# Queries made with their features on the partitions, two heads of 256 tokens at a time, and a second bank for the row scores

### What does this kernel compute?

```python
x = x + attn(layernorm(x))      # x: 8 batches x 256 tokens x 256
x = x + ffn(layernorm(x))       # silu(x Wg) * (x Wu), then Wd; inner width 1024
x = x + conv(layernorm(x))      # ((x Wx) conv_w) * D * silu(x Wz), then W_out; inner width 512
x = x + ffn(layernorm(x))       # the same weights again

def attn(x):                    # 16 heads
    q_latent = layernorm(x @ q_a.T) * w + b          # 192 wide
    q_nope = q_latent @ q_b.T                        # 16 heads x 128
    q_rope = rope(q_latent @ q_rope.T)               # 16 heads x 64
    kv_latent, k_rope = split(x @ kv_a.T)            # 64 and 64 wide
    k_nope, v = split(layernorm(kv_latent) @ kv_b.T) # 16 heads x (128 + 128)
    s = [q_nope, q_rope] @ [k_nope, rope(k_rope)].T / sqrt(192)
    return (softmax(s) @ v) @ o.T

def rope(x): return x * cos + concat(-x[32:], x[:32]) * sin
# ffn weights: cubic spline over 2033 control points each
```

### Which lines change?

The query projection swaps its operands: the weights of one head are stationary and the 256 tokens' latents move, so that features come out on the partitions and no transpose follows. A query block is now one pair of heads with all tokens, kept in a ring of six, with the two heads interleaved as the innermost index. Rope's sine products of one half of the rotary features are written by VectorE 32 partitions away, into a buffer whose latent rows are zero, and GpSimd adds all 128 partitions. The split reads this sum from SBUF. Row scores of tokens 0 to 127 and 128 to 255 have a bank each and are issued together, the maxima of a pair go out by one DMA for each half instead of two, and the sums likewise. Work of ScalarE, VectorE and GpSimd in a step is reordered, the bulk loads of the output weight and of x move to ScalarE's queue, the first four queries get four banks, and filler matmuls are added ahead of the first scores and in step 0. The host passes the rope tables transposed. The diff, cut:

```diff
-G4 = 4
 HG = 8
 LEAD = 4
+RING = 6
...
-        QT = pair(attn, "QT", [P, NH, SEQ])
+        QT = pair(attn, "QT", [P, RING, SEQ, 2])
         kT = pair(attn, "kT", [P, 2, SEQ])
-        Qt = one(attn, "Qt", [P, 2, G4, P])
-        rtmp = one(attn, "rtmp", [P, G4, ROPE])
+        Qt = one(attn, "Qt", [P, LEAD, 2, SEQ])
+        turned = one(attn, "turned", [P, LEAD, 2, SEQ])
+        cs_s = one(attn, "cs_s", [P, 2, SEQ])
...
-        S1, ST0, ST1, Q, QTp, F, U, O = (ps[:, i, :] for i in range(8))
-        ST = (ST0, ST1)
+        S1A, ST0, ST1, Q, S1B, F, U, O = (ps[:, i, :] for i in range(8))
+        ST, S1 = (ST0, ST1), (S1A, S1B)
...
             def query(t, dq, bank=Q):
 
-                idx = dq % 8
-                i, g = idx % 2, idx // 2
+                idx = dq % PAIRS
                 if idx == 0:
                     t.need(pe, f_lo, 5, 5 * (dq // 8) + 5)
                 if t.b == 0 and dq in (0, 4):
                     pe.wait_ge(wq_lo, 2 * (dq // 4) + 2)
                     pe.wait_ge(wqr_lo, dq // 4 + 1)
-                t.need(pe, rope_mul, 8, dq if dq >= LEAD or t.b > 0 else dq - 1)
-                rows, heads = slice(i * P, (i + 1) * P), slice(g * G4, (g + 1) * G4)
-                w1h, w1l, w2s, w2l = (a[:, heads, :].rearrange("p h f -> p (h f)") for a in (*Wq1, Wq2s, Wq2l))
-                f32r_matmul3(pe, bank, ql1[0][:, rows], ql1[1][:, rows], w1h, w1l, True, False)
-                pe.matmul(bank, lhsT=ql2[:, rows], rhs=w2s, start=False, stop=False, skip_group_check=True)
-                pe.matmul(bank, lhsT=ql2[:, rows], rhs=w2l, start=False, stop=True,
-                          skip_group_check=True).then_inc(q_full, 1)
-
-            def turn_query(t, dq):
-                t.need(pe, qtok_done, 8, dq + 1)
-                t.need(pe, qT_lo, 8, dq)
-                for j in range(G4):
-                    last = turn(QTp[:, j * P:(j + 1) * P], Qt[:, dq % 2, j, :])
-                last.then_inc(qt_full, 1)
+                if dq >= LEAD or t.b > 0:
+                    t.need(pe, rope_mul, 8, dq)
+                    t.need(pe, qnope_done, 8, dq)
+                for j in range(2):
+                    h, cols = 2 * idx + j, bank[:, j * SEQ:(j + 1) * SEQ]
+                    f32r_matmul3(pe, cols, Wq1[0][:, h, :], Wq1[1][:, h, :], ql1[0][:], ql1[1][:], True, False)
+                    pe.matmul(cols, lhsT=Wq2s[:, h, :], rhs=ql2[:], start=False, stop=False, skip_group_check=True)
+                    last = pe.matmul(cols, lhsT=Wq2l[:, h, :], rhs=ql2[:], start=False, stop=True, skip_group_check=True)
+                last.then_inc(q_full, 1)
 
             def row_scores(n, i):
 
-                b, s = divmod(n, PAIRS)
-                pe.wait_ge(qT_hi, 8 * b + 2 * (s // 2) + i + 1)
-                if s == 0 and i == 0:
+                b, slot = n // PAIRS, n % RING
+                pe.wait_ge(qT_hi, n + 1)
+                if n % PAIRS == 0 and i == 0:
                     pe.wait_ge(f_lo, 5 * b + 4)
-                if 2 * n + i > 0:
-                    pe.wait_ge(max_done, 2 * n + i)
+                if n > 0:
+                    pe.wait_ge(max_done, 2 * n + i - 1)
                 for j in range(2):
-                    last = pe.matmul(S1[:, j * SEQ:(j + 1) * SEQ], lhsT=QT[0][:, 2 * s + j, i * P:(i + 1) * P],
+                    last = pe.matmul(S1[i][:, j * SEQ:(j + 1) * SEQ], lhsT=QT[0][:, slot, i * P:(i + 1) * P, j],
                                      rhs=kT[0][:, b % 2, :], start=True, stop=True)
                 last.then_inc(s1_full, 1)
 
             def key_scores(n, k):
 
-                b, s = divmod(n, PAIRS)
-                pe.wait_ge(qT_lo, 8 * b + 2 * (s // 2) + 2)
-                pe.wait_ge(row_set[n % 2], 64 * (n // 2 + 1))
+                b, slot = n // PAIRS, n % RING
+                pe.wait_ge(qT_lo, n + 1)
+                pe.wait_ge(row_set[n % 2], 32 * (n // 2 + 1))
                 if n > 0:
                     pe.wait_ge(exp_done, 2 * n + k - 1)
-                keys, heads = slice(k * P, (k + 1) * P), slice(2 * s, 2 * s + 2)
-                q_hi, q_lo = (a[:, heads, :].rearrange("p h q -> p (h q)") for a in QT)
+                keys = slice(k * P, (k + 1) * P)
+                q_hi, q_lo = (a[:, slot, :, :].rearrange("p q j -> p (q j)") for a in QT)
                 f32r_matmul3(pe, ST[k], kT[0][:, b % 2, keys], kT[1][:, b % 2, keys], q_hi, q_lo, True, True) \
                     .then_inc(st_full, 1)
...
                 if n + 1 < LAST:
                     row_scores(n + 1, 0)
+                    row_scores(n + 1, 1)
                 if n + LEAD < LAST:
                     query(t, s + LEAD)
-                if n + 1 < LAST:
-                    row_scores(n + 1, 1)
+                if n == 0:
+                    keep_warm(12, O)
...
-                if n + LEAD - 1 < LAST:
-                    turn_query(t, s + LEAD - 1)
...
-                query(t0, q, (Q, U)[q % 2])
-                if q >= 1:
-                    turn_query(t0, q - 1)
+                query(t0, q, (Q, U, ST0, ST1)[q])
+            keep_warm(16, O)
...
-                act.activation(E[:, m % 2, k, :, n % 2, :], ST[k].rearrange("p (j q) -> p j q", j=2), ACT.Exp,
+                act.activation(E[:, m % 2, k, :, n % 2, :], ST[k].rearrange("p (q j) -> p j q", j=2), ACT.Exp,
...
             def q_nope(t, dq, bank=Q):
                 t.need(act, q_full, 8, dq + 1)
-                t.need(act, qt_full, 8, dq - 1)
-                copy(Qt[:, dq % 2, :, 0:KVL], bank.rearrange("p (h f) -> p h f", f=P)[:, :, 0:KVL]) \
-                    .then_inc(qnope_done, 1)
-
-            def q_turned(t, dq):
-                idx = dq % 8
-                g, i = idx // 2, idx % 2
-                t.need(act, qt_full, 8, dq + 1)
-                copy(QT[0][:, g * G4:(g + 1) * G4, i * P:(i + 1) * P], QTp.rearrange("p (h q) -> p h q", q=P)) \
-                    .then_inc(qT_hi, 1)
+                t.need(act, qT_lo, 8, dq - LEAD + 1)
+                copy(Qt[0:KVL, dq % LEAD, :, :].rearrange("p h q -> p (h q)"), bank[0:KVL, :]).then_inc(qnope_done, 1)
+
+            def q_split(n):
+                act.wait_ge(qnope_done, n + 1)
+                act.wait_ge(qtok_done, n + 1)
+                copy(QT[0][:, n % RING, :, :].rearrange("p q j -> p j q"), Qt[:, n % LEAD, :, :]).then_inc(qT_hi, 1)
...
                     split_q(t, 1)
-                if n + 2 < LAST:
-                    q_turned(t, s + 2)
-                if 1 <= n <= PAIRS // 2:
-                    output_weights(n - 1)
+                if 2 <= n <= PAIRS // 2 + 1:
+                    output_weights(n - 2)
+                if n % 2 == 1 and 0 <= (n - 5) // 2 < GROUPS - 2:
+                    us_split((n - 5) // 2)
+                if n + 3 < LAST:
+                    q_split(n + 3)
                 if s == 5 and b + 2 < NB:
                     split_x(t, 2)
                 if s == 2 and 1 <= b < NB - 1:
                     split_k(t, 1)
-                if n % 2 == 1 and 0 <= (n - 5) // 2 < GROUPS - 2:
-                    us_split((n - 5) // 2)
                 if n + LEAD < LAST:
                     q_nope(t, s + LEAD)
                 if s == 3 and 1 <= b < NB - 1:
                     split_q(t, 1)
                 if n == 0:
                     x_norm(t, 1)
+                if s == 2 and b >= 1 and b + 2 < NB:
+                    x_norm(t, 2)
+                if n % 2 == 0 and s < TAPS and n < LAST:
+                    tap_products(t, s)
...
+                if n % 2 == 1 and s < TAPS and n < LAST:
+                    tap_products(t, s)
...
+            act.dma_start(wo_s[:], wo).then_inc(o_loaded, 16)
+            act.dma_start(X[:, 2 * TT * HID:].rearrange("p (t d) -> p t d", d=HID),
+                          x.rearrange("t p d -> p t d")[:, 2 * TT:, :]).then_inc(x_loaded, 16)
...
                 dve.wait_ge(s1_full, 2 * n + i + 1)
                 if n >= 2:
-                    dve.wait_ge(row_set[n % 2], 64 * (n // 2))
-                dve.tensor_reduce(negmax[:, n % 2, i, :], S1.rearrange("p (j k) -> p j k", k=SEQ),
+                    dve.wait_ge(row_set[n % 2], 32 * (n // 2))
+                dve.tensor_reduce(negmax[:, n % 2, i, :], S1[i].rearrange("p (j k) -> p j k", k=SEQ),
                                   AX.X, ALU.max, negate=True).then_inc(max_done, 1)
 
             def inverse(m):
-                dve.wait_ge(r_in, 32 * (m + 1))
+                dve.wait_ge(r_in, 16 * (m + 1))
...
             def rope(t, dq, bank=Q):
 
-                i = (dq % 8) % 2
-                t.need(dve, qnope_done, 8, dq + 1)
-                t.need(dve, qtok_done, 8, dq)
-                r = bank.rearrange("p (h f) -> p h f", f=P)[:, :, KVL:P]
-                dve.tensor_tensor(Qt[:, dq % 2, :, KVL:P], r,
-                                  cosT[:, i, :].unsqueeze(1).broadcast_to([P, G4, ROPE]), ALU.mult)
-                dve.tensor_tensor(rtmp[:].rearrange("p h (z e) -> p h z e", z=2),
```

(151 more changed lines are left out.)

### Where does the old version spend its time?

The page is one execution under the profiler, slowest core; times in us unless marked ns, Lnnn a source line. Parts: engine busy times, 40 slices in busy tenths (PEclk is TensorE's granted clock), DMA queues, the critical chain, the costliest instruction groups (busy, mean ns, idle before and its releaser), DMA issues.

```text
span 811.1 us, 12763 instructions
## 1 busy us (share of the span) xinstructions
PE 758.3 (93%) x4320; PEld 609.5 (75%) x4320; DVE 440.9 (54%) x1000; ACT 362.1 (45%) x728; POOL 236.9 (29%) x251
## 2 busy tenths in 40 slices
PE   8697989899999999989887899999999999999997
PEld 7464767667676766867655788888788888888886
DVE  3464557557566656656563635455276665445332
ACT  3244656564754746566463523333223333333331
POOL 6724545364554555555251100000000000000000
PEclk9988999999999999999998999999999999999999
DMA  9400131212113131131311120000000000000000
GB/s 286 182 1 15 15 87 28 74 27 67 35 28 77 26 87 28 19 82 29 78 24 47 25 119 1 0 0 1 1 1 2 0 1 1 1 27 26 0 27 26
DMA packets 64536, 32.41 MB, mean 40 GB/s; under 512 B 49632, under 2 KB 57440, under 8 KB 64224
## 3 DMA queue, kind: packets, MB, share of 16 engines
q1 hardware_dynamic: 64336, 31.37, 14.8%
q10 hardware_dynamic: 144, 0.33, 0.1%
HBM read 26.03 MB, written 2.23 MB: 35 GB/s over the span
## 4 chain that ended last, share of the span: by engine, by line
PE 71%; ACT 6%; DVE 6%; DMA 5%; issue 5%; POOL 3%; SPq 3%; DVEq 0%; ACTq 0%; POOLq 0%
PE ps L77 19%; PE ps L78 18%; PE ps L79 18%; PE ps L404 5%; PE ps L276 4%; DMA ctrl_s<-in_ctrl 3%; PE ps L381 3%; ACT E L655 2%; ACT sprod L606 1%; DVE negmax L887 1%; DMA wqb_s<-in_wqb 1%; DMA rB<-rdram 1%; PE ps L362 1%; PE ps L361 1%; PE ps L567 1%
## 5 line engine op out<-in xcount | busy, mean ns | idle before, releaser
L887 DVE TENSOR_REDUCE negmax<-ps 128x2 fp32r<-128x512 f32 x128 | 88.1, 688 | 97.5 <-PE ps L381 95.6
L1043 DVE SCALAR_TENSOR_TENSOR htmp<-ps,silu 128x512 f32<-128x512 f32 x64 | 44.3, 692 | 142.9 <-PE ps L79 133.0
L606 ACT ACTIVATE H_hi<-htmp 128x512 fp32r<-128x512 f32 x80 | 50.6, 632 | 127.5 <-DVE htmp L1043 127.5
L761 ACT ACTIVATE silu<-ps 128x512 f32<-128x512 f32 x80 | 47.9, 598 | 108.6 <-PE ps L79 108.6
L1244 POOL TENSOR_TENSOR mrstd<-mvare,half 128x4 f32<-128x4 f32 x12 | 16.0, 1332 | 268.1 <-DVE mvare L1020 268.0
L381 PE MATMUL ps<-kT_hi,QT_hi 128*128 128x256 f32 x256 | 58.7, 311 | 32.5 <-ACT QT_hi L606 17.6
L381 PEld LDWEIGHTS ps<-kT_hi,QT_hi 128*128 128x128 f32 x256 | 41.3, 193 | 50.2 <-ACT QT_hi L606 25.5
L655 ACT ACTIVATE E<-ps 128x512 f32<-128x512 f32 x128 | 70.9, 593 | 8.9 <-PE ps L79 7.3
L1206 POOL TENSOR_TENSOR rows_s<-rows_s,sprod 128x768 f32<-128x768 f32 x40 | 73.9, 1848 | 3.2 <-ACT sprod L606 2.9
L1157 POOL TENSOR_TENSOR Qt<-Qt,rtmp 128x256 f32<-128x256 f32 x64 | 47.2, 738 | 89.9 <-DVE rtmp L913 89.9
L79 PE MATMUL ps<-Wd_hi,H_lo 128*128 128x256 f32 x256 | 72.4, 283 | 0.0
(11 more groups left out here) (169 smaller groups left out, 1984.9 us busy)
## 6 DMA issues: line engine op xcount, KB each, us to landing
rB<-rdram SPq DMA_DIRECT2D x64, 128.0 KB, 3.0
basis_s<-in_basis SPq DMA_DIRECT2D x8, 768.0 KB, 5.0
QT_hi<-negmax SPq DMA_DIRECT2D x256, 0.5 KB, 2.0
Wn<-rows_s SPq DMA_DIRECT2D x8, 384.0 KB, 3.2
wo_s<-in_wo SPq DMA_DIRECT2D x1, 2048.0 KB, 15.7
out_x<-X SPq DMA_DIRECT2D x4, 512.0 KB, 2.9
wqb_s<-in_wqb SPq DMA_DIRECT2D x2, 768.0 KB, 8.9
X<-in_x SPq DMA_DIRECT2D x1, 1536.0 KB, 19.3
```

What stands on the lines that cost most here:

```text
L606: return act.activation(dst, src, ACT.Copy, **kw)
L761: act.activation(silu[:, j % 2, :], mG[:, j % 2, :], ACT.Silu).then_inc(silu_done, 1)
L887: dve.tensor_reduce(negmax[:, n % 2, i, :], S1.rearrange("p (j k) -> p j k", k=SEQ), AX.X, ALU.max, negate=True).then_inc(max_done, 1)
```

### What were the times without the change?

| what | before |
|---|---|
| device time, median of 3 runs (lowest to highest) | 811.6 us (809.77 to 815.22) |
| the profiled execution's own time / its span | 812.95 / 811.1 us |
| granted TensorE clock, mean | 0.984 |
| busy: TensorE, VectorE, ScalarE, GpSimd | 758.3, 440.9, 362.1, 236.9 us |
| row scores (L381, 256 matmuls): busy / idle just before | 58.7 / 32.5 us |
| of that idle, 180 to 440 us, waited for the split query (8 times) / a maximum (7 times) | 10.3 / 7.6 us |
| DMA issues of the maxima: number, issue to landing | 256, 2.0 us |

### What did the forecast say?

TensorE was taken to set the pace of 64 attention steps, with VectorE close to a second limit. 811.6 - 23 (turns) - 9 (waits) + 9 (VectorE) + 2 (fillers) = about 790 us, range 775 to 809.

### What happened to the run time?

Run time went up by 6.6%.

| | before | after |
|---|---|---|
| device time, median | 811.78 us (809.77 to 815.22, 4 runs) | 865.25 us (863.34 to 868.53, 4 runs) |
| ratio, 95% interval | 1 | 1.0658 (1.0609 to 1.0708) |
| profiled span | 811.1 us | 864.2 us |
| granted TensorE clock, mean | 0.984 | 0.947 |
| busy TensorE / VectorE / ScalarE / GpSimd | 758.3 / 440.9 / 362.1 / 236.9 us | 763.1 / 570.8 / 388.0 / 311.6 us |

The first fence is from the page of the changed kernel: the busy times, and the groups that answer to those of the earlier trace rows (L882 is the maximum, L913 the first of the three products), with those that grew most.

What follows compares the result with a forecast made beforehand.

Steps and rivals of the forecast that it cites:

- The turns: In the attention steps on TensorE: the four query turns leave every step, 0.36 us each step, 64 x 0.36 = 23 us gone.
- the new projection: Query projection on TensorE: ten matmuls of 256 columns in place of five of 512, so 1.2 us stays 1.2 us.
- Two banks and earlier queries: Ahead of the row scores: fewer waits for maximum and split, gaining 8 to 10 us of 32.5 us idle time.
- VectorE's added work and its in-order waits: In attention, VectorE gets close to being the second limit; its in-order waits cost 8 to 10 us of the gain.
- Two products of 256 become three of 512: On VectorE, products of 0.41 us become three of 0.69 us: 1.25 us more per step, 10 us per batch.
- the second limit: VectorE, 42.4 us busy in a batch TensorE alone would do in about 46, gets close to limiting the kernel too.
- The margin: Per batch, VectorE's busy time of 42.4 us was set against about 46 us for TensorE alone.
- GpSimd gets "some tenths of a us" more per step: In each step ScalarE and GpSimd get some tenths of a us more work and have room for it.
- The strongest way to the other side: VectorE keeps half its idle time before maxima; a step takes 6.4 us, kernel about 821; slower by over 1%: 0.11.

### Why was the prediction wrong?

The main cause, outright: the change also moved one instruction of VectorE. The low part of the normalised values, which TensorE needs for the output projection of every second step, had stood ahead of rope (between VectorE's two maxima of the step) and was put behind it, and rope had meanwhile grown to three products of 0.69 us. TensorE waited 73.8 us for it over the changed kernel, 4.9 us over the kernel before. With this instruction alone put back ahead of rope, the changed kernel took 816.0 us in place of 865.3: 49 of the 53 us. The same move made in the kernel before, and nothing else, cost it 18 us (829.7 us). Behind this stands a second cause: with the order put back the kernel is still no faster than before. What the change added to VectorE's work takes the gain, since with one of the three products left out as well (half of the sine part is then not computed) the kernel took 793.9 us.

Point by point:

- **The turns cost 0.36 us a step, 23 us in all, and the new projection costs as much as the old one: right, but hidden.** In the changed kernel four in five of the query's 256-column matmuls start 0.11 to 0.13 us after the one before, as forecast; a sixth start 0.21 to 0.23 us after it. With the order put back, TensorE was busy 742.3 us in place of 758.3, with 28 filler matmuls added. In the changed kernel as it is, it was busy 763.1 us, at a granted clock of 0.90 between 230 and 280 us; with the order put back it is 1.00 there. Behind a wait of 3.4 us for the low part, 256 columns took 0.21 us each, the pace of the lower of the two clock levels.
- **Two banks and earlier queries take away waits ahead of the row scores, worth 8 to 10 us: the waits went, the gain did not come.** This idle time fell from 32.5 to 4.1 us, more than assumed. But a larger wait, ahead of the output projection and with a cause of its own, hid it: 73.8 us in place of 4.9.
- **VectorE's added work and its in-order waits cost 8 to 10 us: this is the step that failed.** It was priced as a share of busy time, with no look at which of VectorE's results stand behind the added work. In the step of the changed kernel with the shortest of the waits that recur, TensorE had query projection and key scores between the row scores and the output, from 249.14 to 251.89, 2.75 us; VectorE had two maxima (1.3), a reciprocal (0.2), three products (2.1) and the low part (0.7), from 249.10 to 253.37, 4.27 us. The difference, 1.5 us, is the idle time of 1.54 us that ended at 253.42. With the low part ahead of rope VectorE's row is 2.1 us shorter, 2.2 us, and fits: in the run with that order the same step has no wait. Other steps keep 0.3 to 2.7 us, 24.6 us in all.
- **Two products of 256 become three of 512 at 0.69 us, +1.25 us per step: the size was right** (0.69 to 0.70 us each), and so was VectorE as the second limit, only not its price. With the order put back, VectorE is busy 45.6 of 50 us and the kernel takes 816.0 us, not the 790 forecast. With one of the three products left out as well, it takes 793.9 us: 22 us for 44 us of work (64 x 0.69), or half. In the kernel before, 68 us more of such work cost 17 us, a quarter. In these two runs the work was dearer where VectorE was closer to TensorE's pace. The margin was also misread: the 50 us taken for eight steps hold 8.3, as a batch of eight took 48.1 us. Per batch the same rows give, as an estimate, 31.1 + 10 = 41 us of VectorE against 45.8 - 2.9 = 43 us of TensorE, not 42.4 against 46.
- **Not in the sum at all: the two engines get in each other's way.** Of the 130 us by which VectorE's busy time rose, 81 are the added length of the products, as forecast, and 36 are the query's low part. It read PSUM and SBUF before and took 0.68 us. Now it reads SBUF twice and took 1.24 us on average, 79.4 us in place of 43.8. One of them starts at 253.28 while GpSimd's sum runs to 254.51, and ends 0.55 us after it, at 255.06; all 30 that started while a sum was running ended 0.54 to 0.56 us after it. The products, with an input in PSUM, took 0.69 to 0.70 us whether GpSimd was working or not. With the sum cut to 8 elements per partition the low part takes 0.69 us between 180 and 440 us, and the kernel 854.3 us, 11 us less. The Trainium skill, "SBUF — State Buffer", section "Who interferes with whom", says that a VectorE instruction with two SBUF inputs contends with a GpSimd instruction that reads SBUF. The same page of the Trainium skill, section "Summary: rules for kernel authors", says that the second of the two to issue is fully blocked until the first finishes. By that rule, the trace agrees: a low part's end follows the end of the sum and not how long the two overlapped.
- **GpSimd gets "some tenths of a us" more per step: too little.** Its sum went from 0.74 to 1.72 us. Of the 64 sums, 8 took 1.3 us; the 55 that took 1.8 us all began while VectorE was at a low part, so this too is the two engines meeting.
- **The strongest way to the other side** was that VectorE keeps half of the idle time ahead of its maxima, for 821 us. The direction was right and the mechanism near, but it names the maxima; the wait that bound was for the output's operand, and it was larger (73.8 us in all).

What stays open: with the order put back, the first residual addition comes at 135.7 us, 9.4 us later than in the kernel before. Most of it is VectorE's work too, since with one product less it comes at 127.7 us. What the lower granted clock at the start costs (0.73 between 60 and 80 us, before 0.83) was not isolated. Nor was the share of fewer meetings with GpSimd in the 49 us: moving the instruction brought the query's low part from 1.24 to 0.94 us too. Cutting the sum, which brought it to 0.76 us over the whole kernel, was worth 11 us in the unmoved order.

### What carries over to other kernels?

When a change adds work to an in-order engine, list what stands behind it in the program and who waits for that; then add up, on each engine, the instructions from an event that both share to the point where one needs the other's result, and compare the two sums. Busy shares don't show it: between 230 and 280 us VectorE was at 81% in the changed kernel, with TensorE idle for it, and at 91% with one instruction moved, in a kernel 49 us faster. Put what the bound engine waits for first, and work that is only needed steps later last.

Moving an operand from PSUM to SBUF on VectorE can cost more than the operation count says, when GpSimd works on SBUF at the same time: here 1.24 us in place of 0.68.

### What did the runs show of the hardware?

- Writing a product 32 partitions away cost VectorE nothing: the products on 32 partitions took 0.69 to 0.70 us for 512 elements, the one on 64 partitions in place 0.69 us, the maximum on 128 partitions 0.69 us. Products of 256 elements on 128 partitions took 0.41 us. In these runs the duration goes by the elements per partition, so rows in a narrow block are dear.
- Interleaving the two heads, 8 bytes from one element of a head to the next, cost nothing that can be seen: the query's low part took 693 ns when GpSimd's sum was short, and the exponentials of the strided PSUM read took 593 ns before and after.
- Issuing the maxima of two heads by one DMA (1 KB) in place of two (0.5 KB each) left the time from issue to landing as it was, 1.9 us in place of 2.0.
- A low part of the query, with two inputs in SBUF, that started while GpSimd added 128x512 in SBUF ended 0.54 to 0.56 us after GpSimd did, 30 times of 30. A GpSimd sum that started while such a VectorE instruction ran took 1.8 us in place of 1.3. Products with an input in PSUM stayed at 0.69 to 0.70 us.
